# SSD stage ordered by rounds with a period of two steps, block matrices placed by DMA, and norms with looked-up roots

**Profiler page.** How to read it: one execution, slowest core, us unless ns; L and a number is a source line. 1 busy time by engine, 2 the same in 40 slices (tenths; PEclk the granted TensorE clock), 3 DMA queues, 4 the chain that set the end, 5 groups by cost and what they waited for, 6 DMA issues and landing times. The chain is left out here.

```text
span 416.4 us, 6799 instructions; the slowest of 8 cores (412.4 to 416.4 us)
## 1 busy us (share of the span) xinstructions
PE 353.6 (85%) x2292; PEld 273.5 (66%) x2292; DVE 286.7 (69%) x767; ACT 242.0 (58%) x548; POOL 185.5 (45%) x155
## 2 busy tenths in 40 slices
PE   6938878799699659678997979899999799999993
PEld 5623332388476438556786879788797498978772
DVE  1589989977767636989697798765367885425213
ACT  2797866413201146837859768877726689982230
POOL 0069999729300033494987677674202532000000
PEclk9988989999755659989999989999969989999998
DMA  6499900008900025512362934543008850000000
GB/s 165 133 208 196 335 17 1 0 16 260 342 14 2 2 65 151 144 51 76 64 166 77 217 83 106 118 131 83 1 2 261 240 125 2 1 2 0 2 1 13
DMA packets 28311, 40.31 MB, mean 97 GB/s; under 512 B 16124, under 2 KB 18332, under 8 KB 27165
## 3 DMA queue, kind: packets, MB, share of 16 engines
q1 hardware_dynamic: 28277, 39.89, 36.0%
HBM read 38.09 MB, written 0.21 MB: 92 GB/s over the span
## 5 line engine op out<-in xcount | busy, mean ns | idle before, releaser
L1935 DVE SCALAR_TENSOR_TENSOR s_acc<-psum,s_conv,s_acc 128x255 f32<-128x255 f32 (+2 forms) x96 | 38.8, 473 | 12.8 <-ACT s_acc L1751 12.5
L421 POOL TENSOR_TENSOR m_drive<-m_dtu,m_b_all 128x1024 f32<-128x1024 f32 x15 | 36.1, 2432 | 22.7 <-DVE m_dtu L700 22.7
L715 DVE TENSOR_TENSOR_SCAN m_state<-psum,m_drive 128x1024 f32<-128x1024 f32 x16 | 36.4, 2283 | 2.5 <-POOL m_drive L421 1.5
L567 PE MATMUL psum<-m_read,ident 128*128 128x512 f32 x52 | 27.1, 650 | 9.8 <-DVE m_read L727 9.7
L1681 PE MATMUL psum<-s_ring_out,s_yg 128*128 128x256 f32 x128 | 32.3, 398 | 1.9 <-DVE s_yg L1990 1.9
L639 ACT ACTIVATE psum<-m_dt,m_a 128x255 f32<-128x255 f32 x64 | 26.6, 461 | 9.2 <-DVE m_state L715 9.2
L1681 PEld LDWEIGHTS psum<-s_ring_out,s_yg 128*128 128x128 f32 x128 | 24.4, 199 | 5.6 <-issue 2.7
L567 PEld LDWEIGHTS psum<-m_read,ident 128*128 128x128 f32 x52 | 9.7, 205 | 23.1 <-DVE m_read L727 14.8
L1888 POOL TENSOR_TENSOR s_sq_sum<-s_sq_sum,s_sq 128x512 f32<-128x512 f32 x15 | 20.9, 1393 | 7.6 <-ACT s_sq L1805 7.4
L1599 PE MATMUL psum<-x_feat,s_ring_in 128*128 128x256 f32 x96 | 23.0, 382 | 0.0
L1751 ACT ACTIVATE s_acc<-psum,s_conv 128x256 f32<-128x256 f32 x32 | 16.2, 558 | 10.5 <-PE psum L167 7.6
(11 more groups left out here) (390 smaller groups left out, 1086.9 us busy)
## 6 DMA issues: line engine op xcount, KB each, us to landing
s_ring_in<-in_s_w_in SPq DMA_DIRECT2D x32, 256.0 KB, 3.8
x_w_gu<-in_x_w_gu SPq DMA_DIRECT2D x1, 4224.0 KB
s_ring_out<-in_s_w_out SPq DMA_DIRECT2D x16, 256.0 KB, 3.9
x_w_dn<-in_x_w_dn SPq DMA_DIRECT2D x1, 2112.0 KB
f_d_w<-in_f_d_w SPq DMA_DIRECT2D x2, 1024.0 KB, 11.7
m_b_all<-m_bc_dram SPq DMA_DIRECT2D x4, 512.0 KB, 7.7
s_w_bc<-in_s_w_bc SPq DMA_DIRECT2D x1, 2048.0 KB, 10.5
a_w_q<-in_a_w_q SPq DMA_DIRECT2D x1, 2048.0 KB, 17.0
```

Source lines behind the costliest of these rows:

```text
L421: return eng.tensor_tensor(drive[:, n % SLOTS, :, :], dtu[:, :, :], b_all[:, n, :].unsqueeze(1).broadcast_to([P, MC, TOK]), ALU.mult)
L567: mm = pe.matmul(psum[:, Y + h, :], sh.ident[:, :], src.rearrange("p m n -> p (m n)"), start=False, stop=n == MS - 1, skip_group_check=True)
L715: v.tensor_tensor_scan(flat(state, n % SLOTS), decay, flat(drive, n % SLOTS), 0.0, ALU.mult, ALU.add).then_inc(scan_done, 1)
L1935: ins = v.scalar_tensor_tensor(out=dst[:, f, back:SEQ], in0=bank(b)[:, f, 0:SEQ - back], scalar=k.conv[:, row, SK - 1 - back:SK - back], i ...
```

**Starting point.**

- median of 3 runs: 417.73 us (417.22 to 420.09)
- span of the profiled execution, slowest core: 416.4 us (other cores 412.4 to 414.0)
- PE busy: 353.6 us, 85%
- DVE busy: 286.7 us, 69%
- ACT busy: 242.0 us, 58%
- POOL busy: 185.5 us, 45%
- 110 to 150 us (thought): PE busy, DVE busy of 40: 29.3, 28.9; granted clock 0.55
- 150 to 175 us (SSD starts): PE busy of 25: 19.4; granted clock 0.84
- 175 to 200 us (SSD): PE busy of 25: 20.4; granted clock 0.93
- 200 to 300 us (SSD): PE busy of 100: 91.9; granted clock 0.97 to 1.00
- 330 to 385 us (attention): PE busy of 55: 52.3; granted clock 0.97

**Task.**

```python
def _layernorm(x, axis=-1, eps=1e-05):
    return (x - mean(x)) / jnp.sqrt(var(x) + eps)

# thought sublayer: a chain of K_STEPS = 4, each on one vector of 256
x_norm = layer_norm(x, in_gamma, in_beta)
thought = x_norm[:, -1, :] @ agg_w + agg_b
for _ in range(K_STEPS):
    t = layer_norm(thought, pn_gamma, pn_beta)          # rsqrt(var + 1e-6)
    t = gelu(t @ d1_w + d1_b)
    thought = thought + (t @ d2_w + d2_b)
out = layer_norm(x + sigmoid(x @ gate_w + gate_b) * (thought @ bc_w + bc_b))

# SSD sublayer: 64 heads of 64, 8 groups, chunks of CS = 32 tokens, 256 tokens
A_cum = cumsum(A * dt2, within each chunk)
L = exp(_segsum(A_c))                                    # 32x32 lower triangle of each chunk and head
M = (C_c . B_c) * L                                      # "scores" times decay
y = M @ hid_c + (C_c . state) * exp(A_cum) + D * hid
yg = y * silu(gate)
out = (norm_w * yg * rsqrt(mean(yg * yg) + 1e-6)) @ out_proj_w.T

# attention sublayer: keys and queries are rms-normed per head
k = k * rsqrt(mean(k * k) + 1e-6);  q = q * rsqrt(mean(q * q) + 1e-6)
```

**Change tried.** Five things, in one diff.

1. Norm factors: ScalarE looks up `Abs_reciprocal_sqrt` of the variance, and VectorE does one Newton iteration (`refine`) instead of the seed and three. This holds for the post-norms of all six sublayers, the steps of thought and the first two factors of attention; the rms factor of SSD and attention's last factors keep three. ScalarE loads the table ahead (`bring_in`), in thought twice per step (root, gelu).
2. SSD: `spread_out` on VectorE is gone; all eight rounds are placed by DMA into matrices that GpSimd clears at the stage's start.
3. SSD: segments, exponentials and subtractions (`take_off`) go one round at a time, every two steps.
4. SSD: combine and scores_dt come a step later than before, and the silu of bc earlier within its step.
5. SSD: the start is ordered anew: the sums are turned ahead of the first x projection, round 0 is carried through before round 1.

```diff
+def minus_half_of(v, out, var, eps, scale=1.0):
+    return v.tensor_scalar(out, var, -0.5 * scale, -0.5 * eps, ALU.mult, ALU.add)
+def refine(v, link, root, minus_half, part):
+    n = root.shape[-1]
+    each = [slice(j, j + 1) for j in range(n)]
+    link.wait()
+    for c in each:
+        link.mark(v.scalar_tensor_tensor(out=part[:, c], in0=root[:, c], scalar=minus_half[:, c], in1=root[:, c], op0=ALU.mult, op1=ALU.mult))
+    for c in each:
+        link.wait(but=n - 1)
+        link.mark(v.scalar_tensor_tensor(out=root[:, c], in0=part[:, c], scalar=1.5, in1=root[:, c], op0=ALU.add, op1=ALU.mult))
+    link.wait()
...
 # PostNorm
+    def prepare(self, act):
+        self.sh.bring_in(act, ROOT)
+    def root(self, act, tiles, ready):
+        act.wait_ge(self.var_ready, ready)
+        act.activation(self.sh.rstd[:, tiles], self.sh.mean_var[:, tiles, 1], ROOT, bias=self.sh.eps[:, 0:1]).then_inc(self.rooted, 1)
...
-        rsqrt_on_vector(v, link, sh.rstd[:, 0:n], sh.mean_var[:, 0:n, 1], sh.tmp(n), LN_EPS)
+        v.wait_ge(self.var_ready, n)
+        minus_half, part = sh.tmp(n)
+        link.mark(minus_half_of(v, minus_half, sh.mean_var[:, 0:n, 1], LN_EPS))
+        v.wait_ge(self.rooted, 1)
+        refine(v, link, sh.rstd[:, 0:n], minus_half, part)
...
 # thought, ScalarE
             for i in range(K_STEPS):
+                act.wait_ge(half_made, i + 3)
+                act.activation(rs, minus_half[:, 0:1], ROOT, scale=-2.0).then_inc(rooted, 1)
+                sh.bring_in(act, ACT.Gelu)
                 act.wait_ge(pre_ready, i + 1)
                 act.activation(hid[:, :], pre[:, :], ACT.Gelu).then_inc(gelu_done, 1)
                 act.activation(hid_parts[:, :, 0], pre[:, :], ACT.Gelu).then_inc(gelu_done, 1)
+                if i < K_STEPS - 1:
+                    sh.bring_in(act, ROOT)
...
 # SSD, DMA queue
             def place_blocks(r):
                 sp.wait_ge(comp_done, r + 1)
-                sp.wait_ge(y_mm, STEPS * (r - 1))
+                if r < BATCH_ROUNDS:
+                    sp.wait_ge(mat_cleared, BATCH_ROUNDS)
+                else:
+                    sp.wait_ge(y_mm, STEPS * (r - 1))
...
+            place_blocks(0)
             for i in range(RING_IN, NPAIR + 1):
...
+                if i == RING_IN:
+                    place_blocks(1)
                 if i % STEPS == 0 and BATCH_ROUNDS <= i // STEPS < NQ:
                     place_blocks(i // STEPS)
...
 # SSD, TensorE step
+                if i == 0:
+                    turn_sums()
                 if not is_early(i):
                     project_x(i)
                 if i == 0:
-                    turn_sums()
+                    spread_sums(0)
+                    group_scores(0)
+                    spread_sums(1)
...
-                if i == 0:
-                    for r in range(BATCH_ROUNDS):
-                        spread_sums(r)
-                        group_scores(r)
...
+                if is_early(i + 1):
+                    project_x(i + 1)
+                if i == 0:
+                    group_scores(1)
                 for r in at(i, 2 * STEPS - 1):
                     group_scores(r)
-                if is_early(i + 1):
-                    project_x(i + 1)
...
 # SSD, ScalarE step
+                    for r in at(i, 2 * STEPS - 1):
+                        bc_silu(r)
...
-                if i % SB == (2 if i < SB else 1) and (i // SB + 1) * BATCH_ROUNDS < NQ:
-                    exponentials((i // SB + 1) * BATCH_ROUNDS, BATCH_ROUNDS)
-                for r in at(i, 2 * STEPS):
-                    bc_silu(r)
+                for r in at(i, STEPS):
+                    exponentials(r)
...
 # SSD, GpSimd step
-                for r in at(i, STEPS):
+                for r in at(i, STEPS - 1):
                     combine(r)
...
-                for r in at(i, 2 * STEPS - 1):
+                for r in at(i, STEPS):
                     scores_dt(r)
...
-                if i % SB == SB - 1:
-                    for r in range((i // SB + 2) * BATCH_ROUNDS, min(NQ, (i // SB + 3) * BATCH_ROUNDS)):
+                for r in at(i, 2 * STEPS):
+                    if r >= 2 * BATCH_ROUNDS:
                         take_off(r)
...
+            for q in range(BATCH_ROUNDS):
+                pool.memset(mat[:, q], 0.0).then_inc(mat_cleared, 1)
...
 # SSD, VectorE step
-                if 1 <= i <= BATCH_ROUNDS:
-                    spread_out(i - 1)
-                for n in range(BATCH_ROUNDS):
-                    if q == (2 if b == 0 else n) and (b + 1) * BATCH_ROUNDS + n < NQ:
-                        segments((b + 1) * BATCH_ROUNDS + n)
...
+                for r in at(i, 2 * STEPS - 1):
+                    segments(r)
```

More of the change, by code:

```diff
@@ L33 @@
 LN_EPS = 1e-5
+FF_EPS = 1e-6
 MI, MS, MR = 512, 16, 128
@@ L275, in vector @@
             for t in range(n):
-                link.wait(but=n - 1)
-                link.mark(v.bn_aggr(sh.mean_var[:, t, :], sh.stats[:, t, :]))
-            link.wait()
-        rsqrt_on_vector(v, link, sh.rstd[:, 0:n], sh.mean_var[:, 0:n, 1], sh.tmp(n), LN_EPS)
+                link.wait(but=n - 1 - t)
+                v.bn_aggr(sh.mean_var[:, t, :], sh.stats[:, t, :]).then_inc(self.var_ready, 1)
+        v.wait_ge(self.var_ready, n)
[3 more added lines that the diff above has]
+        refine(v, link, sh.rstd[:, 0:n], minus_half, part)
         for t in range(n):
@@ L461, in _ @@
             pool.memset(sh.ident[:, :], 0.0).then_inc(const_made, 1)
+            pool.memset(sh.eps[:, 0:1], LN_EPS).then_inc(eps_made, 1)
+            pool.memset(sh.eps[:, 1:2], FF_EPS).then_inc(eps_made, 1)
             pool.wait_ge(const_made, 2)
@@ L664, in _ @@
             act.activation(kv_hi, w_kv, ACT.Copy).then_inc(sh.kv_hi_made, 1)
+            norm.prepare(act)
+            act.wait_ge(eps_made, 2)
             norm.scalar(act)
@@ L1098, in _ @@
             sh.rope.look_up(act)
-            norm.take(act, norm.order[0])
+            norm.prepare(act)
+            last = norm.order[0]
+            norm.root(act, slice(last, last + 1), 1)
+            norm.take(act, last)
         @block.vector
@@ L1127, in _ @@
             norm.add_up(v, n_link, last)
-            rsqrt_on_vector(v, n_link, sh.rstd[:, last:last + 1], sh.mean_var[:, last, 1:2], sh.tmp(1), LN_EPS)
+            v.wait_ge(norm.var_ready, 1)
+            minus_half, part = sh.tmp(1)
+            n_link.mark(minus_half_of(v, minus_half, sh.mean_var[:, last, 1:2], LN_EPS))
+            v.wait_ge(norm.rooted, 1)
+            refine(v, n_link, sh.rstd[:, last:last + 1], minus_half, part)
             norm.normalise(v, last, sh.rstd[:, last:last + 1])
@@ L1171, in stage_thought @@
             "summed", "means_mm", "up_mm", "down_mm", "gate_mm", "bc_mm"))
+        half_made, rooted, out_var, out_rooted = (s("f_" + n) for n in ("half_made", "step_rooted", "out_var", "out_rooted"))
+        minus_half, step = sh.tmp(2)
         gelu_done, gate_ready, beta_added, kv_lo_made = (s("f_" + n) for n in ("gelu_done", "gate_ready", "beta_added", "kv_lo_made"))
@@ L1252, in _ @@
                 act.activation(hid_parts[:, :, 0], pre[:, :], ACT.Gelu).then_inc(gelu_done, 1)
+                if i < K_STEPS - 1:
+                    sh.bring_in(act, ROOT)
             act.wait_ge(gate_mm, NT)
             act.activation(gate[:, :, :].rearrange("p t n -> p (t n)"), psum[:, GATE, :], ACT.Sigmoid).then_inc(gate_ready, 1)
+            norm.prepare(act)
+            act.wait_ge(out_var, NT)
+            act.activation(sh.rstd[:, :], sh.mean_var[:, :, 1], ROOT, bias=sh.eps[:, 1:2]).then_inc(out_rooted, 1)
             norm.scalar(act)
@@ L1269, in norm_factor @@
                 v.wait_ge(summed, n)
-                rsqrt_on_vector(v, link, rs, total, sh.tmp(1), 1e-6, scale=1.0 / DM)
+                minus_half_of(v, minus_half[:, 0:1], total, FF_EPS, 1.0 / DM).then_inc(half_made, 1)
+                v.wait_ge(rooted, n - 2)
+                refine(v, link, rs, minus_half[:, 0:1], step[:, 0:1])
             v.wait_ge(sh.rope.made, 8)
@@ L1278, in _ @@
             v.tensor_copy(last_and_beta[:, :, 1], vec("in_b")).then_inc(u_ready, 1)
-            half, part = sh.tmp(2)
             other = came.order[1]
-            link.mark(half_of(v, half[:, 1:2], sh.mean_var[:, other, 1:2], LN_EPS))
+            v.wait_ge(came.var_ready, 2)
+            minus_half_of(v, minus_half[:, 1:2], sh.mean_var[:, other, 1:2], LN_EPS).then_inc(half_made, 1)
             v.wait_ge(summed, 2)
-            link(half_of(v, half[:, 0:1], total, 1e-6, 1.0 / DM))
-            rsqrt_of_half(v, link, two_rs[:, :], half, part)
+            minus_half_of(v, minus_half[:, 0:1], total, FF_EPS, 1.0 / DM).then_inc(half_made, 1)
+            v.wait_ge(rooted, 1)
+            refine(v, link, two_rs[:, :], minus_half, step)
             v.wait_ge(up_mm, 1)
@@ L1328, in _ @@
             for t in range(NT):
-                link.wait(but=1)
```

(65 more changed lines are left out.)

28 lines of the change are left out of this document (11 added, 17 removed).

**Forecast.** It took a chain of short dependent instructions to bound the norms, and TensorE to pace SSD. 417.7 less 8 (norms) and 6 (SSD: 4 at its start, 2 from GpSimd) gave 403.7, called 404 us, range 397 to 412.

**After the run.** Change in run time: -2.6%.

| kernel | median us | before, same runs | ratio (95% interval) |
|---|---|---|---|
| the change | 406.8 (406.44 to 407.67) | 417.73 (417.22 to 420.09) | 0.974 (0.9694 to 0.9787) |

The kernel became 2.6%, or 11 us, faster. A fourth run of before was disturbed (432.73 us) and is left out of the median and the ratio.

The account below looks back on a forecast made before the run.

Parts of the forecast that it names:

- The start of SSD brings 4 us: SSD start: most of TensorE's waits for the first hidden tile (3.7 us) and first block matrix (2.7 us) go: 4 us.
- GpSimd's work, spread evenly, gives TensorE 2 us: SSD: GpSimd's evenly spread work takes about half of TensorE's 5.0 us of waits for split weights: 2 us.
- The norms bring 8 us: Norm factors: 8 us at nine places plus 1 us in thought's steps, less 1 us of table loads; net 8 us.
- 0.9 us at each of nine places: Six post-norms, thought's last norm and first factor, and the experts' one (a little more): 0.9 us each, 8 us.
- less 1 us of table loads: Table loads of 1.28 us each fall mostly where ScalarE is idle; 1 us is taken back for the others.
- In the steps of thought at most 0.37 us each: Thought's four steps: the product beside the factor ends at 115.07, the reduction starts at 115.44; 1 us together.
- The strongest way to the other side: Table loads at some eight places eat the 8 us, DMA and combine delay TensorE: 422 us; slower by over 1%: 0.03.

Follow-up runs that it names:

- the norms alone: The change's norms with the SSD stage of before, but for the table load ahead of its post-norm's look-up: 414.25 us, ratio 0.9902.
- DMA alone: The change's norms and, of its SSD changes, only the first two rounds' block matrices placed by DMA, in the old order: 413.65 us, ratio 0.9872.
- order alone: The changed kernel with the first two rounds' block matrices spread by VectorE again, not placed by DMA: 413.41 us, ratio 0.9885.

**Why the prediction was right, and where its steps missed.**

The forecast was 404 us, within 397 to 412: 14 us less, 8 from the norms, 4 from the start of SSD and 2 from GpSimd's steadier work. Measured: 406.8 us, 11 us less. Direction and range held; two of the three terms were mis-sized and the third hardly came. That SSD's 6 us came out nearly right is luck: they are 9 won at its start and 4 lost at its end, not 4 and 2.

**The main cause of the measured outcome.** Some 6 of the 11 us come from SSD (mean span of all cores 409.94 us with the norms alone, 403.82 with the whole change). They are made in its first four steps, by two parts of the change that need one another: the new order of the stage's work (rounds one at a time and a new start, which no run takes apart), and the placing of the first two rounds' blocks by DMA. The new order has the first block of decays ready 19.5 us into the stage, not 25.5. With VectorE still spreading it, that block lies 6.2 us until VectorE, in order, gets to it, and its products start at 28.5 us, where with the old order they start at 28.7. Placing by DMA takes the block out of VectorE's order, but is slower in itself (4.3 to 4.8 us from block to products, was 3.2), so with the old order the products start at 29.9 us. Only with both do they start at 25.5. Times: neither 414.25 us, DMA alone 413.65, order alone 413.41, both 406.8. The other 4 to 5 us are the norms': with them alone the kernel took 414.25 us, ratio 0.9902 (0.987 to 0.9935).

**"The start of SSD brings 4 us, from spreads that leave VectorE and a first round that is ready sooner."** The mechanism was right, the size too small, and the two were added up where each needs the other. The sum was taken from the waits of TensorE there (3.7 and 2.7 us), but TensorE's waits are not all that a later start costs: by the fourth of VectorE's gating multiplications (one per step, 16 in all) the pipeline was 9.3 us ahead of before, by the median core. The two spreads were also not 3.12 us each: the second took 2.4 to 2.8, and the first held a wait for GpSimd (last section).

**"GpSimd's work, spread evenly, gives TensorE 2 us."** This is the step that failed. TensorE's waits for GpSimd's split weights did fall, from 5.0 us (4.7 on core 3) to 3.2, and in the middle four steps took 32.8 us instead of 34.8. But from the 4th to the 12th gating multiplication only 0.4 us were won by the median, and the last four steps took 25.2 us instead of 21.1. The step read one engine's waits and left out what rounds one at a time cost ScalarE: exponentials twice as often, each with a load of the exponential's table and one back, 12 loads in the pipeline where before had 6, and the last of them behind the 12th multiplication instead of the 9th. With a Relu in the exponentials' place, which needs no load (and leaves the decay factors out), the last four steps took 22.3 us, the pipeline ended 6.3 us earlier and the kernel took 402.06 us. So by this run the loads make up 2.9 of the 4.1 us lost there; what makes up the rest, no run isolates. The Trainium skill says the same of the cost, in "ScalarE activation tables: per-element evaluation and per-set limits", "What a function is on this engine": two functions in different sets are one table load of 1283 ns apart, and the instruction itself costs the same whichever table is read. The trace agrees: 1283 ns for every load, 1057 to 1062 for the exponentials of these rounds and 1051 to 1063 for the Relus.

**"The norms bring 8 us: 0.9 us at each of nine places, 1 us in the steps of thought, less 1 us of table loads."** The chains got shorter by what was forecast: 1.90 to 0.97 us for two columns (mamba's end), 1.80 to 0.78 for one (attention's and the last). But only 4 to 5 us arrived, for the step took every chain as standing alone, and four don't:

- At attention's end TensorE runs 17 products of ones (x34 in the row), 4.06 us, to keep its clock, and in order ahead of the transposes. They outlast the shorter chain, and by a little they outlasted the old one too: the transposes start 3.90 us after the first of them, and before it was 3.89. The stage stayed at 69.35 us; with 12 products it took 68.25.
- At SSD's end the look-up stands behind ScalarE's reads of context tiles, and the stretch from variance to normalisation grew from 1.90 to 2.78 us. With the look-up put first it was 0.91 us, and the stage 1.0 us shorter.
- After the token experts the norm gained 1.35 us, and then VectorE waited 1.5 us for GpSimd's position tables (core 3), where before it waited 0.8 for TensorE. Behind that, the shorter factor no longer hides the product beside it, wherever that runs at the lower clock: on core 3 it took 1.84 us at a granted clock of 0.50 and VectorE waited 0.81 us for it. The stretch to the first gelu went from 8.62 to 8.84 us by the median, 9.38 on that core and 8.21 on core 1, where the product took 1.03 us at 1.00.
- In the last stage the table load stands ahead of the last copy out of PSUM and delays it by 0.7 us; 0.4 us were left of 1.0.

Lines for the first three, core 3. The end of attention after (PE in the clock's products, transposes at L331) and before (the same, at L295), the end of SSD after (variance ready, reads, look-up), and the product beside thought's first factor:

```profile
365.49 4.06 PE L245 MATMUL psum<-ones 128*128 128x128 f32 x34
...
367.45 0.41 DVE L285 TENSOR_SCALAR own_tok<-own_tok,mean_var,rstd 128x256 f32<-128x256 f32 x1
369.39 0.38 PE L331 MATMUL psum<-ident,own_tok 128*128 128x128 f32 x2
```

```profile
374.31 4.06 PE L222 MATMUL psum<-ones 128*128 128x128 f32 x34
...
378.20 0.38 PE L295 MATMUL psum<-ident,own_tok 128*128 128x128 f32 x2
```

```profile
296.34 0.30 DVE L310 BATCH_NORM_AGGREGATE mean_var<-stats 128x2 f32<-128x6 f32 x2
...
298.28 0.38 ACT L1432 ACTIVATE a_ctx_val<-psum 128x256 f32<-128x256 f32 x1
...
298.54 0.30 ACT L280 ACTIVATE rstd<-mean_var,eps 128x2 f32<-128x2 f32 x1
...
298.88 0.35 DVE L143 SCALAR_TENSOR_TENSOR rs_tmp<-rstd,rs_tmp 128x1 f32<-128x1 f32 x2 [2.04 <-ACT rstd L280]
```

```profile
107.78 1.84 PE L1267 MATMUL psum<-f_last_and_beta,f_agg_w 128*128 128x2 f32 x8
...
109.73 0.16 DVE L1349 TENSOR_TENSOR f_agg_bias<-psum,f_small 128x2 f32<-128x2 f32 x1 [0.81 <-PE psum L1267]
```

In the first fence the tile is normalised at 367.86 us and the transposes start at 369.39, when the products (to 369.55, as modelled) let them; in the second it is normalised at 377.70 and they start at 378.20. In the third the look-up's input is there at 296.64 us and it runs at 298.54, right after a read.

**"In the steps of thought at most 0.37 us each."** Right: the four gelus are 1.07 us closer together over three steps, 0.36 us a step. The two table loads per step ran beside other work, as was assumed.

**The strongest way to the other side,** 422 us with the loads in the chain and TensorE held up by the later combine, did not come, but half of its mechanism is real: the table loads hold up the pipeline, in SSD and, but for 0.7 us in the last stage, not at the norms. TensorE did not wait for a placed block in the changed kernel.

**What to carry to other kernels.**

A shorter chain pays only where nothing else was sized to its old length or stands in order ahead of its successor: look for products that keep the clock, for reads in the queue of the engine that takes over the work, and for a neighbour that was nearly as late. Making a result earlier and moving the next operation off an engine that works in order can each be worth little and together much, so try them as a pair before either is dropped. Two pipelines with different periods are compared after whole periods of both, or a phase is taken for a loss. And when a batch of two is cut into single rounds, count what each call of the function brings with it, table loads above all.

**What the runs showed of the hardware.**

The clock at SSD's end. The last output product (8 matmuls, 1.97 us at full clock) took 3.50 us on core 3 before and 3.54 after. Busy time by stretch of the changed kernel, core 3, and of before, core 2: window, its length, busy us of PE, PEld, DVE, ACT and POOL, then the granted clock, the share of DMA and GB/s.

```profile
286.00:289.00 3.00, 2.98 (x25) 2.25 (x25) 0.11 (x1) 2.96 (x6) 1.27 (x1) 1.00 0.00 0
291.00:295.00 4.00, 4.00 (x15) 3.31 (x15) 1.89 (x15) 0.00 (x0) 0.00 (x0) 0.57 0.02 4
```

```profile
299.00:302.00 3.00, 2.61 (x28) 2.28 (x24) 0.69 (x1) 1.43 (x3) 0.65 (x1) 1.00 0.00 0
302.00:304.00 2.00, 2.00 (x12) 1.79 (x12) 1.72 (x14) 0.00 (x0) 0.00 (x0) 1.00 0.04 8
```

The granted clock fell to 0.57, close to the lower of its two levels (1.2 of 2.4 GHz), after TensorE had been through short sums on one column (288.87 to 289.92 us and 290.30 to 291.35) and the waits between them; on core 2 before it stayed at 1.00 through the same work, and the stage's end was 1.6 us shorter (9.2 us from the 16th multiplication, 10.8 on core 3). In the changed kernel all eight cores have the longer end (11.5 to 11.6 us), with the norms alone two of eight, with DMA placing in the old order six. Why a core falls on one side or the other, no run isolates.

VectorE's spread slows GpSimd beside it. GpSimd's addition of 128x512 takes 1.27 us alone and took 3.32 us at 178.06 us before, under the spread of 3.12; its subtraction took 3.10 us under the spread of 2.68 where that is back in the new order. The Trainium skill has a rule for it, in "SBUF — State Buffer", "SBUF: two separate sides": the port pair that the two share is an exclusive lock for a VectorE instruction with two SBUF inputs beside a GpSimd one that reads SBUF, and the loser waits for its whole length. The trace agrees: each of the two began while a spread ran and ended a little under one own length (1.27 and 1.05 us) after the spread's end, at 181.38 us with the spread's at 180.26, and at 176.38 with 175.48. It works the other way round too. Both spreads began while an instruction of GpSimd ran and ended 2.14 to 2.15 us after that one's end; a spread with none ahead of it took 2.28 us. So of the 3.12 us some 0.9 were a wait for GpSimd.
